# A graph attention layer on 8 cores: rows in the core's own order, x turned on TensorE

## What was changed

The nodes of each core are rotated on the host, so that the core's own 1,024 rows are x tiles 0 to 7; the adjacency's columns are rotated alike. The loads of x_t and x_own go. TensorE turns tiles 0 to 7 in two groups of four into PSUM, and ScalarE copies each group into xt_own ahead of its first column factors. The column scores of tiles 4 to 7 come from the matmuls that make the row scores by column, now two columns wide, and VectorE takes them out of PSUM in one operation. The residual reads x_all. The second piece of x is loaded ahead of the adjacency; the late parameters are loaded after pair 28, and wt is made behind ScalarE's loop over the pairs. Of the seven matmuls near the start that only keep TensorE busy, ahead of the row scores, three stay.

```diff
--- before.py
+++ after.py
...
@@ -190,8 +190,9 @@
         SCORES_AT = [[] for p in range(PAIRS)]
-        for n, at in enumerate([0, 1, 2, 3, 4, 5, 6, 8, 9]):
-            SCORES_AT[at] += range(QUAD * (n + 1), QUAD * (n + 2))
+        for n, at in enumerate([None, 1, 2, 3, 4, 5, 6, 8, 9]):
+            if n > 0:
+                SCORES_AT[at] += range(QUAD * (n + 1), QUAD * (n + 2))
         for t in range(5 * GROUP, TILES):
@@ -266,13 +267,12 @@
             x_load(0)
-            sp.dma_start(xt_own[:], x_t[:]).then_inc(xt_in, 16)
+            x_load(1)
             for p in range(PAIRS):
                         sp.dma_start(adj_ring[:, 0, k * R:(k + 1) * R], adj_t[0, :, k * R:(k + 1) * R]).then_inc(first_in[k], 16)
-                    x_load(1)
                 else:
@@ -282,8 +282,7 @@
                     x_load(X_AFTER[p])
-                if p == PAIRS // 2:
-                    sp.dma_start(x_rows[:], x_own[:]).then_inc(x_rows_in, 16)
+                if p == PAIRS - 4:
                     sp.dma_start(par[:, EARLY:PARAMS], params[:, EARLY:PARAMS]).then_inc(late_in, 16)
@@ -327,9 +326,9 @@
-            act.wait_ge(w_ps, 2)
-            nc.scalar.copy(w1_col[:], psum[:, 1, 0:P]).then_inc(w1_sb, 1)
             act.wait_ge(w_ps, 3)
+            nc.scalar.copy(w1_col[:], psum[:, 1, 0:P + 1]).then_inc(w1_sb, 1)
+            act.wait_ge(w_ps, 4)
             nc.scalar.activation(e0[:, 0:1], psum[:, 5, 0:1], ACT.Identity, bias=par[:, COLS + 3:COLS + 4]).then_inc(e0_step, 1)
@@ -383,6 +382,9 @@
+            for n in range(2):
+                act.wait_ge(xt_ps, n + 1)
+                nc.scalar.copy(xt_own[:, n * 512:(n + 1) * 512], psum[:, n, :]).then_inc(xt_sb, 1)
             column_factors(0)
@@ -402,14 +404,12 @@
                     sum_of_squares(SQUARES_AT[p])
-                if p == PAIRS - 6:
-                    act.wait_ge(late_in, 16)
-                    act.wait_ge(tops_done, 1)
-                    nc.scalar.mul(wt[:], par_part(WT_AT), tops[:, 4:5]).then_inc(wt_made, 1)
                 if p == 4 * PPG:
                     nc.scalar.activation(u[:], s1_col[:, 2:4, :], ACT.Exp).then_inc(u_exp, 1)
+            act.wait_ge(late_in, 16)
+            act.wait_ge(tops_done, 1)
+            nc.scalar.mul(wt[:], par_part(WT_AT), tops[:, 4:5]).then_inc(wt_made, 1)
             act.wait_ge(range_step, 3)
@@ -483,6 +483,7 @@
             nc.tensor.matmul(psum[:, 1, 0:P], par_part(W_AT), repeated[:, 0, :], start=True, stop=True).then_inc(w_ps, 1)
+            nc.tensor.matmul(psum[:, 1, P:P + 1], par_part(W_AT), par_part(COLS + 1, 1), start=True, stop=True).then_inc(w_ps, 1)
             nc.tensor.matmul(psum[:, 5, 0:2], repeated[:, 2, :], par_part(COLS, 2), start=True, stop=True).then_inc(w_ps, 1)
@@ -495,17 +496,25 @@
             pe.wait_ge(index_step, 8)
-            nc.tensor.matmul(psum[:, 6, 8:9], index_row[:], mean_of[:, 0:1], start=True, stop=True).then_inc(index_ps, 1)
-            keep_busy(5)
-            pe.wait_ge(first_top, 2)
-            nc.tensor.matmul(psum[:, 7, 0:2], mean_of[:], top_part[:], start=True, stop=True).then_inc(tops_ps, 1)
+            nc.tensor.matmul(psum[:, 6, 16:17], index_row[:], mean_of[:, 0:1], start=True, stop=True).then_inc(index_ps, 1)
             keep_busy(2)
-            pe.wait_ge(xt_in, 16)
+            pe.wait_ge(ident_made, 1)
+            pe.wait_ge(w2_sb, 1)
+            for n in range(2):
+                pe.wait_ge(x_in[n], 16)
+                for k in range(QUAD):
+                    last = nc.tensor.transpose(psum[:, n, k * P:(k + 1) * P], x_all[:, n * QUAD + k, 0:D], ident[:])
+                last.then_inc(xt_ps, 1)
+                if n == 0:
+                    pe.wait_ge(first_top, 2)
+                    nc.tensor.matmul(psum[:, 7, 0:2], mean_of[:], top_part[:], start=True, stop=True).then_inc(tops_ps, 1)
+            keep_busy(1)
             for n in range(R // 256):
+                pe.wait_ge(xt_sb, n // 2 + 1)
                 own_scores(n)
             for b in range(BLOCKS):
-                last = nc.tensor.matmul(psum[:, 6, b:b + 1], xt_own[:, b * P:(b + 1) * P], w1_col[:, 0:1], start=True, stop=True)
+                last = nc.tensor.matmul(psum[:, 6, 2 * b:2 * b + 2], xt_own[:, b * P:(b + 1) * P], w1_col[:, P - 1:P + 1], start=True, stop=True)
             last.then_inc(s1_col_ps, 1)
...
@@ -628,7 +637,7 @@
                 for t in tiles:
-                    if t in (0, QUAD):
+                    if t == 0:
                         dve.wait_ge(x_in[t // QUAD], 16)
@@ -726,16 +735,23 @@
-                dve.wait_ge(x_rows_in, 16)
                 dve.wait_ge(late_in, 16)
-                nc.vector.tensor_tensor(x_rows[:], x_rows[:],
+                nc.vector.tensor_tensor(x_rows[:], x_all[:, 0:BLOCKS, 0:D],
                                         par_part(B_ROWS).rearrange("p (a d) -> p a d", a=1).to_broadcast([P, BLOCKS, D]),
                 dve.wait_ge(s1_col_ps, 1)
-                nc.vector.tensor_scalar(s1_col[:, 0, :], psum[:, 6, 0:BLOCKS], e0[:, 1:2], tops[:, 2:3], ALU.add, ALU.subtract).then_inc(s1_col_step, 1)
+                nc.vector.tensor_scalar(s1_col[:, 0, :], psum[:, 6, 0:2 * BLOCKS].rearrange("p (b a) -> p b a", a=2)[:, :, 0], e0[:, 1:2], tops[:, 2:3], ALU.add, ALU.subtract).then_inc(s1_col_step, 1)
+            def own_column_scores():
+                dve.wait_ge(s1_col_ps, 1)
+                dve.wait_ge(s2_done, QUAD)
+                nc.vector.tensor_scalar(s2_neg[:, QUAD:GROUP],
+                                        psum[:, 6, 2 * QUAD:2 * GROUP].rearrange("p (b a) -> p b a", a=2)[:, :, 1],
+                                        -1.0, None, ALU.mult).then_inc(s2_done, GROUP - QUAD)
@@ -790,6 +806,7 @@
                     row_scores()
+                    own_column_scores()
                     dve.wait_ge(first_pos, 1)
...
@@ -1025,10 +1042,8 @@
         in_maps.append({
-            "adj_t": _np.ascontiguousarray(adj[own].reshape(rows, pairs, PAIR, P).transpose(1, 3, 2, 0)).reshape(pairs, P, PAIR * rows),
-            "x_groups": x_groups,
-            "x_t": _np.ascontiguousarray(x[own].T),
-            "x_own": _np.ascontiguousarray(x[own].reshape(rows // P, P, d).transpose(1, 0, 2)),
+            "adj_t": _np.ascontiguousarray(_np.roll(adj[own], -c * rows, axis=1).reshape(rows, pairs, PAIR, P).transpose(1, 3, 2, 0)).reshape(pairs, P, PAIR * rows),
+            "x_groups": _np.roll(x_groups, -c, axis=0),
             "params": params,
```

More of the change, by code:

```diff
@@ L62, with gat_rows @@
 WT_AT, B_ROWS, PARAMS = (EARLY + n * D for n in range(3))
-def gat_rows(nc, adj_t, x_groups, x_t, x_own, params, out):
-    R = x_t.shape[1]
+def gat_rows(nc, adj_t, x_groups, params, out):
+    R = adj_t.shape[2] // PAIR
     N = x_groups.shape[0] * x_groups.shape[1] * GROUP
@@ L102, in gat_rows @@
         w2_row = sb("w2_row", [P, D], F32)
-        w1_col = sb("w1_col", [P, P], F32)
+        w1_col = sb("w1_col", [P, P + 1], F32)
         e0 = sb("e0", [P, 2], F32)
@@ L145, in gat_rows @@
         times_w = lambda b: psum[:, b, P:P + D]
-        params_in, late_in, xt_in, x_rows_in = sem("params_in"), sem("late_in"), sem("xt_in"), sem("x_rows_in")
+        params_in, late_in, xt_ps, xt_sb = sem("params_in"), sem("late_in"), sem("xt_ps"), sem("xt_sb")
         x_in = [sem(f"x_in{r}") for r in range(GROUPS + 1)]
@@ L622, in _ @@
             dve.wait_ge(index_ps, 1)
-            nc.vector.tensor_copy(index_col[:], psum[:, 6, 8:9]).then_inc(index_sb, 1)
+            nc.vector.tensor_copy(index_col[:], psum[:, 6, 16:17]).then_inc(index_sb, 1)
             dve.wait_ge(index_step, 8)
@@ L1001, in _ @@
                                                        ALU.mult, ALU.add).then_inc(norm_done, 1)
-_INS = ["adj_t", "x_groups", "x_t", "x_own", "params"]
+_INS = ["adj_t", "x_groups", "params"]
 def kernel(x, adj, L0_gnn_W, L0_gnn_b_W, L0_gnn_a_vec, L0_gnn_b_a):
```

## What the kernel has to compute

```python
h = x @ W.T + b_W
a1, a2 = a_vec[:128], a_vec[128:]
e = (h @ a1)[:, None] + (h @ a2)[None, :] + b_a[0]
e = where(e > 0, e, 0.2 * e)
scores = where(adj > 0, e, -9e15)
y = x + softmax(scores, axis=1) @ h
out = (y - mean(y)) / sqrt(var(y) + 1e-5)
```

## Where the time went without the edit

| | us |
|---|---|
| time, median of 3 runs | 158.2 (157.5 to 158.3) |
| the profiled execution, its own time | 158.4 |
| its span on the slowest core (core 4) | 156.5 |
| spans of the 8 cores | 153.5 to 156.5 |
| TensorE busy | 136.9 (87%) |
| VectorE busy | 139.4 (89%) |
| ScalarE busy | 129.0 (82%) |

### One profiled run, no edit

One profiled execution on the slowest core, in us unless ns is written; L12 is line 12 of the kernel. 1 busy time (PEld: TensorE's weight loads), 2 busy tenths in 40 slices (PEclk: granted clock), 3 DMA queues, 4 the chain that ended last, 5 costly groups with the idle time before them and its releaser, 6 DMA issues.

```text
span 156.5 us, 4198 instructions; the slowest of 8 cores (153.5 to 156.5 us)
## 1 busy us (share of the span) xinstructions
PE 136.9 (87%) x1615; PEld 122.4 (78%) x1615; DVE 139.4 (89%) x379; ACT 129.0 (82%) x176; POOL 1.1 (1%) x10
## 2 busy tenths in 40 slices
PE   6997786969897799999999997999999999799620
PEld 1685676968786699999999996998999999699520
DVE  4579999999999999999986979999999999877780
ACT  3168879799987999999996999897999999635660
POOL 2000000000000000000000000000000000000000
PEclk9999999999999689999999999999999999999985
DMA  4999999999999999999999999999999200000111
GB/s 79 190 260 378 318 325 323 330 349 318 342 336 339 350 333 338 341 355 326 301 336 335 343 324 343 335 350 347 331 341 322 86 4 0 4 2 0 50 52 48
DMA packets 7800, 39.87 MB, mean 255 GB/s; under 512 B 864, under 2 KB 2144, under 8 KB 3808
## 3 DMA queue, kind: packets, MB, share of 16 engines
q1 hardware_dynamic: 7776, 39.56, 76.5%
HBM read 39.03 MB, written 0.52 MB: 253 GB/s over the span
## 4 chain that ended last, share of the span: by engine, by line
DVE 26%; DMA 19%; ACT 10%; PE 8%; issue 6%; DVEq 0%; ACTq 0%
DMA adj_ring<-adj_t 19%; DVE edge L714 6%; ACT sign L351 6%; DVE parts L699 4%; DVE prod L665 4%; PE psum L519 3%; DVE masks L719 3%; PE psum L517 3%; DVE masks L724 3%; ACT scaled L383 2%; DVE scrap L638 2%; ACT edge L369 1%; DVE y L860 1%; ACT parts L364 1%; PE psum L556 1%
## 5 line engine op out<-in xcount | busy, mean ns | idle before, releaser
L517 PE MATMUL psum<-parts,masks 128*128 128x258 f16 x512 | 119.8, 275 | 10.0 <-DVE masks L724 6.8
L519 PE MATMUL psum<-parts,masks 128*128 128x129 f16 x1024 | 119.8, 223 | 0.0
L519 PEld LDWEIGHTS psum<-parts,masks 128*128 128x128 fp8e4 x1024 | 100.6, 98 | 7.2
L351 ACT ACTIVATE sign<-s_row,s_neg 128x1024 int8<-128x1024 f32 x63 | 68.5, 1137 | 0.0
L517 PEld LDWEIGHTS psum<-parts,masks 128*128 128x128 fp8e4 x512 | 50.7, 99 | 12.7 <-DVE masks L724 7.8
L714 DVE TENSOR_SCALAR edge<-adj_ring 128x1024 uint8<-128x1024 int32 (+1 forms) x31 | 27.8, 896 | 2.7 <-DMA adj_ring<-adj_t 2.7
L369 ACT ACTIVATE edge<-adj_ring,half 128x1024 int8<-128x1024 int32 x19 | 21.7, 1141 | 5.1 <-DMA adj_ring<-adj_t 5.1
L719 DVE SCALAR_TENSOR_TENSOR masks<-edge,sign 128x512 uint32<-128x512 uint32 (+1 forms) x33 | 22.2, 674 | 1.3 <-ACT edge L369 0.5
L724 DVE SCALAR_TENSOR_TENSOR masks<-edge,masks 128x512 uint32<-128x512 uint32 (+1 forms) x33 | 22.2, 673 | 0.3
L665 DVE TENSOR_TENSOR prod<-x_all,vk 128x1032 f32<-128x1032 f32 (+1 forms) x17 | 19.7, 1166 | 0.2
L699 DVE TENSOR_TENSOR parts<-prod,parts 128x1032 f16<-128x1032 f32 x15 | 18.4, 1228 | 0.0
(11 more groups left out here) (87 smaller groups left out, 64.8 us busy)
## 6 DMA issues: line engine op xcount, KB each, us to landing
adj_ring<-adj_t SPq DMA_DIRECT2D x31, 1024.0 KB, 26.8
x_all<-x_groups SPq DMA_DIRECT2D x7, 516.0 KB, 27.9
adj_ring<-adj_t SPq DMA_DIRECT2D x2, 512.0 KB, 9.4
x_all<-x_groups SPq DMA_DIRECT2D x2, 258.0 KB, 6.8
xt_own<-x_t SPq DMA_DIRECT2D x1, 512.0 KB, 5.7
x_rows<-x_own SPq DMA_DIRECT2D x1, 512.0 KB, 26.8
out<-o SPq DMA_DIRECT2D x8, 64.0 KB, 1.6
par<-params SPq DMA_DIRECT2D x1, 128.0 KB, 26.5
```

Of the source, the lines that this page charges most:

```text
L351: nc.scalar.activation(sign[:, p % SIGN_RING, k * R:(k + 1) * R], s1_row[:], ACT.Sign, bias=s2_neg[:, t:t + 1], scale=-1.0).then_inc(sign_ ...
L517: nc.tensor.matmul(acc_pos(b), mask(0), part(0, 0, PARTS), start=(t == 0), stop=(t == TILES - 1), skip_group_check=True)
L519: last = nc.tensor.matmul(acc_neg(b), mask(1), part(1, lo, lo + DA), start=False, stop=(t == TILES - 1 and lo > 0), skip_group_check=True)
```

## A guess before measuring

The prediction took the adjacency's arrival to set VectorE's end, with TensorE passing on only its idle time. It summed 2.0 + 0.7 - 0.5 to some 2.2 us faster, forecasting 156.0 us, range 154.0 to 158.2.

## Timing with the edit

Change in run time: -0.74%.

The changed kernel takes 156.62 us (156.17 to 157.64, 12 runs) and the kernel before, measured beside it, 157.99 us; the ratio is 0.9926 with a 95% interval of 0.9902 to 0.9951. That is faster by 0.7% of the time. The profiled execution took 156.66 us, with a span of 154.8 us on its slowest core, core 2; the eight spans now lie between 154.0 and 154.8 us. The core moved 38.84 MB, 1.03 MB less than before.

What follows compares the result with a forecast made beforehand.

Steps and rivals of the forecast that it cites:

- the adjacency's arrival paces VectorE: From 63 us on: adjacency arriving near 90 us sets VectorE's end; 1.05 MB less, an estimated 3.1 us, removes its 2.7 us waiting.
- What VectorE gains: VectorE's masks end some 3.3 us earlier: 2.7 us of waiting and 0.9 us of scores, against about 0.3 us.
- the start: Before the first tile: two ScalarE copies out of PSUM, 0.69 us each, make it start an estimated 0.5 us later.
- way to a slower end: At the start: turning, copying and longer score chain delay the first tile 3 us, giving near 159.3 us; slower had chance 0.12.
- only 2.0 us of VectorE's gain: Near the end: TensorE can pass on only its idle time there, about 2 us.
- The further 0.7 us: Before 63 us: an earlier adjacency spares TensorE perhaps 0.7 us.
- The move of W's scaling behind ScalarE's loop: Behind ScalarE's loop over the pairs: making wt later should cost nothing or 0.3 us.
- the sum: Whole kernel: 2.0 + 0.7 - 0.5, a gain of some 2.2 us.

## Afterwards

### Why the prediction held, and which of its terms did not

The cause of the gain is the 1.05 MB that the core no longer loads. With both loads put back, and everything else as changed, the kernel took 160.24 us beside 160.62 us of the kernel before, a ratio of 0.9971 whose interval includes 1. With only the load in the middle put back it took 158.02 us beside the same 160.62 us. Without either, the changed kernel stood at 0.9788 of a before of 160.21 us and at 0.9926 of a before of 157.99 us. The prediction had this right: it said that the adjacency's arrival paces VectorE and that the waits go, and VectorE's waits for the adjacency, up to 2.7 us on a core before, were gone on all eight cores after. While the queue is full it moves 331 to 342 GB/s a core (windows of 13 and 17 us on the slowest cores before and after), so 1.05 MB is an estimated 3.1 us of arrival. The Trainium skill, page "DMA: Bandwidth & Descriptors", section "Where 436 GB/s comes from", puts HBM's limit for one core at about 358 GB/s; these windows lie a little below it, and windows of 2.5 us in this trace, at 318 to 374 GB/s, on both sides of it.

What VectorE gains was forecast as 3.3 us: 2.7 us of waiting and 0.9 us of four scores, less 0.3 us for the operation in their stead. To compare, take VectorE's stretch from the start of its first mask to the start of its last (of the two masks of a pair, the second). On the slowest cores (core 4 before, core 2 after) it went from 119.9 to 115.8 us, which is 4.1 us. Of these the scores are 0.9 us net where 0.6 was forecast (with them alone put back the stretch is 116.7 us on most cores, as on the one core before that did not wait). About 3.2 us are waiting: 2.7 us its own for the adjacency, and most of the rest for edges that ScalarE made late, as this line of the slowest core before says (total us, times, longest):

```profile
DVE masks L719 <- ACT edge L369: 0.5, 2, 0.3
```

Both parts were thus somewhat too small.

The term that failed is the start, "an estimated 0.5 us later". The first mask came 1.6 us later in the median over the cores (13.4 to 15.0 us) and 2.1 us later on the slowest ones (13.6 to 15.7 us). The prediction counted the two copies out of PSUM and took it that the rest of the chain would run as before. But the first column factors stand behind both copies, at 9.90 instead of 8.56 us on the slowest cores, and the second half of the row scores waits for the second copy; on the slowest core after, the eight row-score matmuls also took 3.2 us instead of 1.9. The prediction's way to a slower end, a first tile 3 us later, was therefore nearer than it looked. The time of 159.3 us that it gave for that does not follow from its own terms: 2.0 + 0.7 - 3.0 is a loss of 0.3 us, or 158.5 us.

The prediction passed on only 2.0 us of VectorE's gain, because it took TensorE, which can give back only the idle time that it has near the end, for the limit. The size fits. On the slowest core before, TensorE idled 2.1 us between 57.5 and 142 us, on the slowest core after not at all, and the matmuls of its last tile started 1.9 us earlier. The reason does not hold: in both kernels and on all cores that last tile starts 12.3 or 12.4 us behind VectorE's last mask, and when three more copies kept ScalarE busy 1.4 us longer at the start, TensorE did not make it up, although it still idled 4 to 5 us between 16 and 52 us in that run: the time rose by 1.37 us. VectorE's unbroken stretch sets the end, and TensorE follows it, but with little to spare: in the changed kernel it idles 0.6 us between 57.5 and 142 us on five cores and not at all on the other three. The further 0.7 us, for what an earlier adjacency spares TensorE before 63 us, had no row behind it; VectorE's 2.7 us of waiting on the slowest core all lay behind 63 us, and no run shows the term.

The net on the slowest cores is 4.1 - 2.1 = 2.0 us at the last mask, 1.9 us at the last tile and 1.7 us in the profiled executions; the medians of the time differ by 1.4 us, where 2.2 us were forecast. That the time of 156.62 us still came near the forecast of 156.0 us is partly luck: a gain that was too small and a start that was much too small took from each other.

Finally, the sum added terms that don't add. With the turning left out, the first mask came as early as 13.1 us, and yet the time was 157.18 us, a ratio of 0.9784 against the changed kernel's 0.9788. Cores that started early waited for the adjacency again, one of them 2.4 us, and that one had the latest last mask of the eight, 132.2 us. The end is the later of two things, the start plus VectorE's own work (115.8 us after, 116.7 us before), and the adjacency's arrival. The change moved the second ahead by an estimated 3 us, and put the first back by 1.6 us of start less 0.9 us of work. In these runs a later start then cost nearly its full length, and an earlier one on some of the cores brought nothing that could be measured.

That the gain is larger beside a slower kernel before fits the same waiting, but is only argued: the three times of the kernel before are from different groups of runs, at least two of them on different chips, and the slower ones were not profiled. The kernel with both loads put back was, on one of these chips, and there VectorE waited 1.1 to 3.5 us for the adjacency, against 0 to 2.7 us in the profile of the kernel before. The move of W's scaling behind ScalarE's loop, which the prediction put at 0 to 0.3 us, was not tried by itself; five of the eight cores show TensorE waiting 0.4 us for it, ahead of masks that it would have waited for anyway.

### What to carry to other kernels

Where an engine works without a gap behind a full queue, take one instruction that recurs in every stage and note its first and last start on each core: a stretch that is the same on all cores is work, and what exceeds it is waiting. Bytes taken off the queue pay for as long as somebody waits for what lies behind them, and the price is then paid by whoever makes the data instead; if that work stands ahead of the first tile, reckon the whole chain up to the first tile and not the added operations alone. The end is the later of the two, so a gain on one side counts only up to the other.

### What the runs showed of the hardware that was not expected

At the start TensorE's speed differs from core to core in the same execution. In the kernel before, five matmuls of 512 columns that only fill time took 2.21 us on core 4, and six of them a few microseconds later took 1.46 us:

```profile
5.87 2.21 PE L478 MATMUL psum<-busy 128*128 128x512 f16 x5
...
11.91 1.46 PE L478 MATMUL psum<-busy 128*128 128x512 f16 x6
```

On core 2 the same five already took 1.24 us:

```profile
5.54 1.24 PE L478 MATMUL psum<-busy 128*128 128x512 f16 x5
```

The first row is 442 ns for each matmul, the others 243 and 248, so by these durations the engine was at the lower of its two levels, 1.2 GHz, in the first row and at 2.4 GHz in the others, though the granted clock of these windows reads 1.00. The Trainium skill, page "TensorE: Matmul & The Clock Gate", section "Part 1: The HAM clock gate", says that the throttled state is the default and that activity releases it, and gives 426.7 and 215.7 ns for 512 columns at the two levels; the rows, which include the full length of their last matmul, lie 4 to 15% above these figures. In the changed kernel this hits the row scores, on cores 2 and 0 (minimum, median and maximum ns; first and last start):

```profile
L492 PE MATMUL psum<-xt_own,w_col x8: 379/634/634, 9.6 to 12.4; 128*128 128x256 f32 x8
```

```profile
L492 PE MATMUL psum<-xt_own,w_col x8: 379/379/379, 9.2 to 10.7; 128*128 128x256 f32 x8
```

The eight take 1.3 us longer on core 2 from the first start to the last. These two cores have the latest and the earliest of the first masks, 15.7 and 14.8 us, so this is likely a large part of that spread; the rise of the clock was not varied by itself.

Near 51 us TensorE idles for 1.95 us, and on some cores its granted clock falls behind that, on others not. Cores 0 and 1 of the changed kernel (stretch and its length in us, then PE, PEld, DVE, ACT and POOL busy, granted clock, DMA share, GB/s):

```profile
50.00:52.50 2.50, 0.54 (x8) 0.47 (x8) 2.50 (x6) 2.50 (x4) 0.00 (x0) 1.00 0.98 344
52.50:55.00 2.50, 2.50 (x25) 2.20 (x23) 2.50 (x11) 2.50 (x4) 0.00 (x0) 0.64 1.03 364
55.00:57.50 2.50, 2.50 (x25) 2.20 (x23) 2.50 (x8) 2.50 (x3) 0.00 (x0) 0.68 0.97 318
```

```profile
50.00:52.50 2.50, 0.55 (x9) 0.34 (x6) 2.46 (x8) 2.50 (x4) 0.00 (x0) 1.00 1.05 374
52.50:55.00 2.50, 2.50 (x36) 2.36 (x34) 2.50 (x11) 2.50 (x4) 0.00 (x0) 1.00 0.96 328
55.00:57.50 2.50, 2.47 (x34) 2.17 (x32) 2.50 (x6) 2.50 (x3) 0.00 (x0) 1.00 1.02 338
```

Core 0 makes 25 matmuls in 2.5 us where core 1 makes 36, and still their last tiles start at 143.0 and 143.1 us. From 57.5 to 142 us TensorE is busy without a gap on core 0, and idle for 0.63 us on core 1:

```profile
57.50:142.00 84.50, 84.50 (x1101) 79.71 (x1099) 81.65 (x185) 77.81 (x101) 0.00 (x0) 1.00 0.72 244
```

```profile
57.50:142.00 84.50, 83.87 (x1085) 78.48 (x1083) 81.89 (x187) 77.93 (x101) 0.00 (x0) 1.00 0.72 244
```

So TensorE just makes the loss up, out of the little idle time that it had. Its last tile starts 12.4 us behind the last mask on the three cores whose clock fell, and 12.3 us on the others. With VectorE much faster than here, TensorE would set the end on such cores; that is an inference from these rows, and no run tried it.
